# Graph layer: scaling gathered rows on ScalarE instead of VectorE

**Profile.** How to read it: one execution, slowest core, us unless ns; L and a number is a source line. 1 busy time by engine, 2 the same in 40 slices (tenths; PEclk the granted TensorE clock), 3 DMA queues, 4 the chain that set the end, 5 groups by cost and what they waited for, 6 DMA issues and landing times.

```text
span 7365.5 us, 172109 instructions
## 1 busy us (share of the span) xinstructions
PE 4982.5 (68%) x37697; PEld 3809.9 (52%) x37698; DVE 4707.4 (64%) x20137; ACT 3292.9 (45%) x6793; POOL 4869.1 (66%) x4793
## 2 busy tenths in 40 slices
PE   2566656665666566656566777777777777777787
PEld 1455545554555455545455565555555555555556
DVE  4666656665666566656667666666666666666666
ACT  0444434443434343434344345555555555555552
POOL 6577777777777777777777546555555555555552
PEclk9877777776777677777777769999999989999996
DMA  3122222222222222222222211111001111111111
GB/s 73 34 40 41 41 39 40 40 41 38 41 40 41 38 41 40 40 38 41 40 40 42 44 32 24 20 20 20 20 20 20 20 20 20 20 20 20 19 20 27
DMA packets 664652, 241.43 MB, mean 33 GB/s; under 512 B 572106, under 2 KB 587764, under 8 KB 664002
## 3 DMA queue, kind: packets, MB, share of 16 engines
q0 software_dynamic: 152112, 158.10, 11.2%
q1 hardware_dynamic: 511989, 78.71, 6.1%
HBM read 221.91 MB, written 14.53 MB: 32 GB/s over the span
## 4 chain that ended last, share of the span: by engine, by line
PE 37%; issue 28%; DVE 18%; DVEq 8%; ACT 3%; POOL 3%; ACTq 1%; another core or an unknown queue 1%; DMA 0%; SPq 0%; POOLq 0%
PE MP L1294 11%; PE EDP L1373 6%; DVE acc L1181 6%; DVEq L1172 5%; DVE arena L1232 5%; PE MP L1473 4%; PE MP L1292 4%; PE MP L1484 3%; POOL arena L627 2%; PE HB L1468 2%; PE EDP L1468 2%; PE HB L1362 2%; DVEq L1181 1%; DVE L L941 1%; ACT arena L1649 1%
## 5 line engine op out<-in xcount | busy, mean ns | idle before, releaser
L627 POOL DMA_INDIRECT arena<-in_x_dram,idxg x3125 | 3109.1, 995 | 1021.1 <-issue 943.8
L679 POOL DMA_INDIRECT arena<-x_by_node,pair x1589 | 1681.7, 1058 | 1193.7 <-PE MP L1484 759.3
L1564 ACT ACTIVATE acc<-MP 99x511 f32 x782 | 467.2, 597 | 1901.1 <-PE MP L1294 1900.4
L1473 PE MATMUL MP<-arena 128*128 128x192 bf16 x9457 | 1291.1, 260 | 0.0
L941 DVE SCALAR_TENSOR_TENSOR L<-iota,loT,EDP 128x128 f32<-128x128 f32 x3136 | 954.1, 340 | 476.0 <-PE EDP L1373 471.4
L1292 PE MATMUL MP<-zrow 1*99 1x512 bf16 x782 | 359.7, 460 | 1224.3 <-DVE U L966 902.9
L1649 ACT ACTIVATE arena<-HB 128x392 bf16<-128x392 f32 x1536 | 752.9, 497 | 964.0 <-PE HB L1468 953.3
L1294 PE MATMUL MP<-U,L 128*99 128x128 f32 x6256 | 1089.9, 329 | 0.0
L1473 PEld LDWEIGHTS MP<-arena 128*128 128x128 bf16 x9457 | 920.3, 104 | 198.8 <-issue 47.5
L1294 PEld LDWEIGHTS MP<-U,L 128*99 128x99 f32 x6256 | 890.5, 200 | 212.7 <-issue 212.7
L1232 DVE TENSOR_SCALAR arena<-L,pair 128x392 bf16<-128x392 f16 x3072 | 947.0, 320 | 6.4 <-issue 6.2
(11 more groups left out here) (283 smaller groups left out, 6125.6 us busy)
## 6 DMA issues: line engine op xcount, KB each, us to landing
arena<-in_x_dram,idxg POOLq DMA_INDIRECT x3125, 2.4
L<-in_edge_attr_dram SPq DMA_DIRECT2D x781, 64.0 KB
arena<-x_by_node,pair POOLq DMA_INDIRECT x1589, 2.4
tile_lists<-lsb SPq DMA_DIRECT2D x25, 128.0 KB, 2.2
acc<-in_x_dram SPq DMA_DIRECT2D x1, 3104.0 KB
pair<-tile_lists SPq DMA_DIRECT2D x96, 32.0 KB
arena<-in_x_dram SPq DMA_DIRECT2D x13, 224.0 KB
x_by_node<-arena SPq DMA_DIRECT2D x13, 224.0 KB
```

Source lines behind the costliest of these rows:

```text
L627: g.indirect_dma_start(Gt[:, half * BT + k * GT + j, :], None, x[:, :], bass.IndirectOffsetOnAxis(ap=idxg[:, half, k * GT + j:k * GT + j + ...
L679: g.indirect_dma_start(ring[:, s % 2 * GT + j, :], None, x1_dram[:, :], bass.IndirectOffsetOnAxis(ap=lst_idx[:, s, 2 * GT + j:2 * GT + j + ...
L1473: mm = t.matmul(SB, A[half][:, h, :], X[:, half * HH + h, :], start=(half == 0 and h == 0), stop=(half == 1 and h == HH - 1), skip_group_c ...
```

**Timings so far.**

| what | value |
|---|---|
| time, median of 3 runs | 7381.87 us (7367.44 to 7384.58) |
| profiled execution: time, span | 7367.19 us, 7365.5 us |
| mean granted TensorE clock, share of full speed | 0.811 |
| busy over the span: PE, DVE, ACT, POOL | 4982.5, 4707.4, 3292.9, 4869.1 us |
| from 600 to 4100 us: clock by stretch | 0.71 to 0.75 |
| the row gathers of the first layer | start at 36.6 us, the last at 4167.8 us |
| DVE multiply that the change takes away (L963), mean | 426 ns, 654 of them from 600 to 4000 us |
| turn from one block to the next: starts of the last and the first L1292 | 2029.96 and 2049.70 us |
| seven ACT copies of 128 columns in a row (L1616) | 1.51 us, 295 ns each |
| TensorE idle 1.16, 1.21 and 1.22 us (from 2002.09, 2015.79, 1927.13) | each followed by a sum of 1.84 to 1.96 us |
| TensorE idle 0.88, 0.89, 0.92, 0.97 and 1.21 us (from 1920.98, 2009.63, 2023.42, 1934.75, 1941.00) | each followed by a sum of 1.05 or 1.06 us |

**Reference program.**

```python
z = h @ fc_w.T
e = leaky_relu((z @ a_src)[src] + (z @ a_dst)[dst])
w = exp(e - emax[dst])                       # emax: maximum of e over the edges of a destination
alpha = w / denom[dst]                       # denom: sum of w over the edges of a destination
h_out[dst] += alpha[:, None] * z[src]        # scatter-add over edges
x = layernorm(x + h_out)
messages = concat([x[src], edge_attr]) @ msg_w + msg_b
x = layernorm(x + x @ self_w + self_b + segment_sum(messages, dst) / max(deg, 1))
```

**Modification.** The multiplication of the four tiles of a batch by their weights, one VectorE operation of 128 x 256, becomes four ScalarE operations of 128 x 64, each with a weight per partition as its scale. They stand between the one-hot operations and the eviction of the same batch, behind a wait until the buffer of `SR` is free. The sum on TensorE gets a wait on them. The gathers wait on the same semaphore as before, which ScalarE now raises.

```diff
@@ VectorE, weigh
                 v.wait_ge(agg, n + 1)
-                v.tensor_tensor(SR[:, sl, :, 0:D], Gt[:, bass.ds((b % 2) * BT + q0, QT), :],
-                                WD[:, bass.ds(q0, QT), 0:1].to_broadcast([P, QT, D]), ALU.mult).then_inc(rows_scaled, 1)
                 v.tensor_copy(SR[:, sl, :, D:C0], WD[:, bass.ds(q0, QT), :])
@@ TensorE, sum_batch
                 offs = offsets(n)
+                t.wait_ge(rows_scaled, n + 1 + 2 * BB)
                 t.wait_ge(onehots, n + 1)
@@ ScalarE
+            def scale_rows(b, i, sl):
+
+                n = b * BB + i
+                alone(a, agg, n + 1)
+                for j in range(QT):
+                    k = bass.ds(i * QT + j, 1)
+                    w = a.activation(SR[:, sl, j:j + 1, 0:D], Gt[:, bass.ds((b % 2) * BT + i * QT + j, 1), :], ACT.Copy,
+                                     scale=WD[:, k, 0:1].rearrange("p t o -> p (t o)"))
+                w.then_inc(rows_scaled, 1)
+
...
                         onehot_of_hi(b + 1, i * 2 + sl, sl)
+                        scale_rows(b, i * 2 + sl, sl)
                         evacuate(MPb[sl], CS, b * BB + i * 2 + sl, mp_free)
...
                 for sl in range(2):
+                    scale_rows(NB - 1, i * 2 + sl, sl)
                     evacuate(MPb[sl], CS, (NB - 1) * BB + i * 2 + sl, mp_free)
```

**Forecast.** GpSimd's row gathers bound the first layer; the change closes a ScalarE-TensorE loop: 27 x 5.6 + 19.7 = 171 us per block against 147.6, about 610 us over 26 blocks plus 20, giving 8010 us, between 7650 and 8300.

**Outcome.** New time over old: 1.1669, so slower.

The changed kernel takes 8605.76 us (8599.93 to 8613.42), the kernel before on the same chip 7375.01 us: 1.1669 times as long, 95% interval 1.1648 to 1.1689. It is slower, as forecast, but by 1231 us where 628 were predicted, and outside the range.

What follows compares the result with a forecast made beforehand.

Steps and rivals of the forecast that it cites:

- the pace before: First layer: GpSimd's row gathers, 0.995 us plus 0.30 us issue each, set about 147 us per block; compute engines idle some 33 us.
- the worthless saving: VectorE, each batch: removing one 0.42 us operation buys nothing, as VectorE isn't the limit.
- the closed loop: ScalarE and TensorE, first layer: eviction, pair, scaling and sum form one loop, 4.8 us warm, 6.0 us at half clock.
- the sum of the predicted times: First layer: 171 us per block against 147.6, over 26 blocks about 610 us more, plus about 20 for the last block.
- The turn between blocks: Between first-layer blocks: 19.7 us of each block's compute, added to 27 loops.
- The last block: End of the first layer, without one-hot pairs: adds about 20 us.
- the price of an operation: ScalarE scaling: 0.248 us per 64-column operation, about 0.09 us overlapped; four need 0.71 us, 0.9 with waits and addresses.
- the way from the eviction's start through the pair: ScalarE, within the loop: eviction plus one-hot pair end 2.19 us after the eviction's start.
- the clock: TensorE: idles about 2 us in each warm loop, so clock low more often than not; loop 5.6 us on average.
- The other side: First layer: clock stays full, loop 4.7 us, block compute 147 us matches gathers, time stays 7385 us; within 0.3% chance 0.05.

**Why the prediction was right in kind and too small in size.**

**Main cause.** The four operations were placed between ScalarE's one-hot pair and its eviction of the same batch, and TensorE's sum waits for them. Sum, eviction, next pair, next scaling and next sum then follow one another, and nothing in this circle overlaps. A batch takes 6.24 us at half clock, a block of 28 batches 187.2 us, against 144.8 us before, when the row gathers set the pace. The proof: with the same four operations issued one batch earlier, ahead of the previous eviction, ScalarE did the same 822 us of scaling and the kernel took 7357.89 us, 0.11% less than the kernel before. The change as given took 8605.76 us.

**Right: the pace before and the worthless saving.** The prediction read 1.3 us per row gather as the pace of the layer, and about 33 us of idle compute per block. It said that taking 0.42 us from VectorE buys nothing. It bought nothing that counts: the variant with the scaling ahead is within 0.11%.

**Right: the closed loop.** The prediction put sum, eviction, pair and scaling in one loop. The timeline shows just that, and one run separates its parts. With VectorE scaling as before and TensorE's sum only made to wait for the pair of its batch, the kernel took 7516.4 us: the order alone uses up the idle time and adds 156 us. The remaining 1090 us or so come with the four operations in that loop and with the clock that they lower.

**Wrong: the sum of the predicted times.** It forecast 8010 us where 8605.76 were measured. It put a block at 27 x 5.6 + 19.7 = 171 us against 147.6 before, 23 us more; it was 187.2 against 144.8, 42.4 us more. Its terms:

- The loop was mis-sized by 0.5 us in 5.6. The intervals between sums within the first 27 blocks average 6.11 us, which is 27 x 0.51 = 14 of the missing 19 us. Had the two lengths been the predicted 4.8 and 6.0 us, the measured share of half clock would have made it 5.75, so the clock's share is about 0.15 of the 0.51 us, and the lengths themselves the rest.
- The turn between blocks took 22.2 us on average and not 19.7, 2.5 us more. The gather pace of before was 144.8 us per block and not 147.6, 2.8 us. The prediction's own 1.295 us per gather make 145 us for 112 of them, not the 147 that it wrote.
- It let 26 blocks grow where 27 did, another 42 us.
- The last block has no pairs. It was put at 20 us more and cost 72, as it had been running at 2.1 us per batch and now takes 4.9 us, the same loop without the pair.

Together 27 x 42.4 + 72 = 1217 us of the first layer, where the prediction had about 630.

**Why the loop was too short: the price of an operation.** The prediction took 0.248 us for a 64-column operation, from a copy with a constant scale, and 0.71 us for four; with waits and addresses 0.9. These four read their scale from memory: 333 ns each, 1.05 us for four, and 0.24 to 0.40 us from their end to the sum, so 1.3 to 1.45 us. This term is 0.4 to 0.5 us too small; the way from the eviction's start through the pair, put at 2.19 us, took 2.00 and gave 0.2 back. So the loop took 6.24 us instead of 6.0 from a start at half clock. From a start at full clock it took 5.42 instead of 4.8, because the sum mostly fell to half clock on its way: 2.08 us to the eviction and not 1.72. The Trainium skill, "ScalarE: Activation LUTs", section "What ACT_TABLE_LOAD costs", says that each per-partition pointer operand adds about 93 ns and that operations in a row overlap by about 93 ns. The trace agrees: 333 against 248 ns is 85 ns, and (1.05 - 0.333) / 3 = 0.239 us from start to start is an overlap of 94 ns. With two operations of 128 columns in their place, 0.68 us, the kernel took 8136.52 us, 469 us less.

**Why the loop was too short: the clock.** The prediction saw that longer idle gaps of TensorE would lower its clock, and took a mean of 5.6 us, which is two loops in three at half clock. 593 of 753 began so, 79%, and the granted clock was 0.56 from 600 to 4600 us against 0.71 to 0.75 in that layer before. Length and clock feed each other in these kernels. A loop of 4.11 and 5.36 us (pair in the order, no scaling) began at half clock in 46% of its rounds, one of 4.84 and 5.85 us (two operations) in 61%, one of 5.42 and 6.24 us (the change) in 79%. The length isn't all of it: with the pair's wait ahead of the register loads, a loop of 5.23 and 6.32 us stood at 71%. With 16 needless matmuls in each gap the clock was 0.79 and the changed kernel took 8067.57 us, 538 us less. The Trainium skill, "TensorE: Matmul & The Clock Gate", section "What's actually happening", says that the throttled clock is the default and that activity releases it. The run with the added matmuls agrees, with a clock of 0.79 against 0.56.

**The other side** was a loop of 4.7 us at full clock, hidden under the gathers. Neither half came true: even with the clock mostly raised by added matmuls the rounds from full clock took 5.28 us, and in the change the clock was low.

**What to carry to other kernels.**

Before work moves to a less busy engine, write down what that engine does between the two ends of the wait: an operation put behind one that waits for the consumer's last result closes a loop, and from then on every microsecond in it counts, on each engine in turn. Issue such work one buffer ahead; the same operations then fit in the gaps, as here (7358 against 8606 us). Size a loop from rows of the same kind of operation (a scale in memory, not a constant), and expect TensorE's clock to fall as its gaps grow.

**What the runs showed that was not expected.**

A wait placed one line too early cost 1041 us. With the sum's wait on the pair ahead of its register loads the kernel took 8557.83 us, behind them 7516.4 us. The distance from the pair's end to the sum was 1.31 us on average against 0.31, the intervals at half clock 6.32 against 5.36 us. The profile shows this time only as "issue".

The profile's releaser can be a coincidence. It puts 1209.6 us of the waits ahead of the changed kernel's sum down to VectorE's one-hot matrix `U`, though the `U` that a sum needs was done 6.0 us before it on average. With the scaling 0.37 us shorter the same wait is put down to the scaling (1206.0 us), and the sum starts 0.07 us before that later `U` does.

The second layer, whose code is the same, took 27 to 28 us longer from its first to its last eviction into `A` in the kernels with the scaling on ScalarE (2862.2 us in the change, 2861.2 us with the scaling one batch ahead) than in the kernel before (2834.4 us), and its gathers averaged 1096 to 1100 ns against 1058. All four kernels with ScalarE's scaling show it, and the two others with VectorE's don't (1059 ns). In the first layer the variant one batch ahead had the shorter gathers, 982 against 995 ns, 13 x 3125 = 41 us in all, and its last sum started at 4218.2 us, not 4251.3. What causes either wasn't tried.
